# Attention step of a fused kernel: masked minimum of negated, scaled scores; cosine product read from PSUM; low value products issued behind the next head's scores

**Profiler page.** How to read it: one execution, slowest core, us unless ns; L and a number is a source line. 1 busy time by engine, 2 the same in 40 slices (tenths; PEclk the granted TensorE clock), 3 DMA queues, 4 the chain that set the end, 5 groups by cost and what they waited for, 6 DMA issues and landing times. The chain is left out here.

```text
span 1402.1 us, 28460 instructions
## 1 busy us (share of the span) xinstructions
PE 1310.0 (93%) x7280; PEld 1074.7 (77%) x7280; DVE 1134.7 (81%) x2469; ACT 847.9 (60%) x2123; POOL 846.5 (60%) x982
## 2 busy tenths in 40 slices
PE   5976999999999999999999999999999999999969
PEld 4765878778887877788787878878777777878747
DVE  6455888888888888888888888888888887889754
ACT  5224666676666667666666766666666666666610
POOL 3307666666666666667666666666666666666220
PEclk9997999999999999999999999999999999999989
DMA  7244333322333333233333323333332333332041
GB/s 280 97 136 134 109 112 112 103 96 90 108 108 112 112 103 99 88 107 108 112 112 103 98 89 107 108 112 112 103 102 87 109 105 112 112 103 76 6 124 61
DMA packets 77268, 149.61 MB, mean 107 GB/s; under 512 B 10816, under 2 KB 31680, under 8 KB 76992
## 3 DMA queue, kind: packets, MB, share of 16 engines
q1 hardware_dynamic: 64960, 115.80, 25.5%
q0 software_dynamic: 12288, 33.57, 7.5%
HBM read 138.32 MB, written 11.01 MB: 107 GB/s over the span
## 5 line engine op out<-in xcount | busy, mean ns | idle before, releaser
L891 ACT ACTIVATE prob<-prob,neg_top,r_q 128x640 f32<-128x640 f32 x256 | 235.7, 921 | 327.8 <-DVE neg_top L990 326.4
L801 POOL DMA_INDIRECT kv<-in_kv,rows x256 | 264.0, 1031 | 107.3 <-issue 54.5
L974 DVE TENSOR_TENSOR pt_lo<-ps,pt_hi 128x512 fp32r<-128x512 f32 x320 | 218.7, 683 | 31.8 <-ACT pt_hi L887 31.5
L983 DVE CUSTOM_DVE_ANT_0 prob<-ps,mask 128x640 f32<-128x640 f32 x256 | 207.6, 811 | 7.3 <-PE ps L288 2.9
L1101 PE MATMUL ps<-cst,prob 128*128 128x128 f32 x1280 | 195.6, 275 | 2.7 <-DVE prob L1003 2.2
L887 ACT ACTIVATE pt_hi<-ps 128x512 fp32r<-128x512 f32 x320 | 188.7, 590 | 12.1 <-PE ps L1101 11.4
L286 PE MATMUL ps<-w_hi,xs 128*128 (+1 forms) x512 | 181.2, 354 | 13.9 <-DVE w_lo L966 12.0
L1101 PEld LDWEIGHTS ps<-cst,prob 128*128 128x128 f32 x1280 | 154.5, 140 | 45.4 <-DVE prob L1003 11.4
L286 PE MATMUL ps<-kt_hi,qt_hi 128*128 128x320 f32 x512 | 181.5, 354 | 4.1 <-DVE top L983 3.3
L287 PE MATMUL ps<-w_lo,xs 128*128 (+1 forms) x512 | 175.0, 342 | 0.0
L288 PE MATMUL ps<-w_hi,xs 128*128 (+1 forms) x512 | 174.8, 341 | 0.0
(11 more groups left out here) (241 smaller groups left out, 3073.8 us busy)
## 6 DMA issues: line engine op xcount, KB each, us to landing
xs<-x_split SPq DMA_DIRECT2D x64, 512.0 KB, 3.3
mask<-mask_tab SPq DMA_DIRECT2D x64, 320.0 KB, 3.9
w_raw<-in_att_w SPq DMA_DIRECT2D x63, 320.0 KB, 2.9
rope<-rope_tab SPq DMA_DIRECT2D x64, 256.0 KB, 3.6
kv<-in_kv,rows POOLq DMA_INDIRECT x256, 3.0
prob<-in_att_w SPq DMA_DIRECT2D x1, 2560.0 KB, 12.9
mask_tab<-mask_part SPq DMA_DIRECT2D x8, 320.0 KB, 2.2
x<-in_x SPq DMA_DIRECT2D x2, 1024.0 KB, 8.2
```

The source lines that it names most:

```text
L801: pool.indirect_dma_start(kv[p][:, j, :], None, t["kv"], bass.IndirectOffsetOnAxis(ap=rows[p][:, j:j + 1], axis=0)).then_inc(kv_in[p], 16)
L891: act.activation(prob[:, i.parity, h, :], prob[:, i.parity, h, :], ACT.Exp, bias=neg_top[:, h:h + 1], scale=r_q[i.parity][:, h:h + 1], acc ...
L974: dve.tensor_tensor(out, ps[:, bank, 0:width], hi_part.bitcast(F32), ALU.subtract).then_inc(lo_done, 1)
L983: dve.tensor_tensor_reduce(prob[:, p, h, :].rearrange("p (a k) -> p a k", a=2), ps[:, BANK_S + 2 * (h % 2):BANK_S + 2 * (h % 2) + 2, 0:KEY ...
```

**Timings so far.**

| | before |
|---|---|
| time, median of 3 runs (range) | 1407.61 us (1406.3 to 1408.17) |
| span of the profiled execution | 1402.1 us |
| TensorE matmul busy (PE) | 1310.0 us, 93% |
| VectorE busy (DVE) | 1134.7 us, 81% |
| ScalarE busy (ACT) | 847.9 us, 60% |
| GpSimd busy (POOL) | 846.5 us, 60% |
| 700 to 1000 us: PE, DVE, ACT, POOL busy | 290.5, 258.8, 200.0, 200.5 us of 300 |
| L1137, third value product (PE) | 320 of them, busy 139.3 us, idle before them 36.0 us, released by pt_lo of L974 (DVE) |
| L983, masked maximum (DVE) | 256 of them, busy 207.6 us, 811 ns each |
| L990, maximum times norm, 128x1 (DVE) | 256 of them, busy 158.6 us, 620 ns each |
| L1018, cosine product (DVE) | 64 of them, busy 111.4 us, 1740 ns each |
| L891, exponential (ACT) | 256 of them, busy 235.7 us, 921 ns each |

**Task.**

```python
# q: 32 heads of 128, k and v: 8 heads; x (8, 128, 512); 512 cached keys, gathered by page, and 128 new ones
q = rope(rmsnorm(x @ Wq.T, q_norm_w), pos)     # t * rsqrt(mean(t*t) + 1e-6) * w
k = rope(rmsnorm(x @ Wk.T, k_norm_w), pos)
v = x @ Wv.T
k_all, v_all = concat([k_cache[block_table], k]), concat([v_cache[block_table], v])
scores = einsum('bqhd,bkhd->bhqk', q, repeat(k_all, 4)) * (1 / sqrt(128))
scores = where(valid, scores, -1e30)
o = einsum('bhqk,bkhd->bqhd', softmax(scores), repeat(v_all, 4))
att = o.reshape(8, 128, 4096) @ Wo.T
```

**Modification.** The normed query is no longer scaled after the product. The norm weight of the queries is negated once, so the scores come out negated; the scale (1/sqrt(128) folded into the norm's power) is applied in the masked operation, which now multiplies, adds a positive mask and takes the row minimum. The exponential then uses a constant scale of -1 and the minimum as bias, and the 128x1 product between the two (L990) and the two scalings L1073 and L1074 are gone. The next query's cosine product reads the projection in PSUM instead of its copy in SBUF, and the key and value projection, which reuses that bank, waits for the product instead of the copy. On TensorE the third matmul of each value product, which needs the low probabilities, is issued after the following head's scores (blocks 0 to 2), after the key and value projection (block 3) or after the turning of the queries (block 4).

```diff
@@
 GW = QW + KVW + OW
 CHUNK = GW // SEQS
 LW = CT * (DM + P)
-SCALE = 1.0 / float(np.sqrt(P))
-MASKED = -1e30
+MASKED = 1e30
+RMS_EPS = P * 1e-6
 
 
 TWO_PI_1 = 6.28125
@@
     def tables(self, dve, link):
 
         dve.wait_ge(self.trig, 2)
+        link(dve.tensor_scalar(self.normw[:, 0:P], self.normw[:, 0:P], -1.0, None, ALU.mult))
         link(dve.tensor_scalar(self.turns[:, :, :], self.sin[:, :, :], -1.0, None, ALU.mult))
         for j in range(4):
             if j >= 2:
@@
         ssq_q, ssq_k = sb("ssq_q", [P, QPK]), sb("ssq_k", [P, 1])
         rms_q, rms_k = sb("rms_q", [P, QPK]), sb("rms_k", [P, 1])
         minus_half = sb("minus_half", [P, QPK])
-        r_q, neg_r_q = pair("r_q", [P, QPK]), pair("neg_r_q", [P, QPK])
+        r_q = pair("r_q", [P, QPK])
         qt_hi, qt_lo = sb("qt_hi", [P, QPK * P], F32R), sb("qt_lo", [P, QPK * P], F32R)
         kt_hi, kt_lo = sb("kt_hi", [P, KEYS], F32R), sb("kt_lo", [P, KEYS], F32R)
         v_hi, v_lo = pair("v_hi", [P, KT + 1, P], F32R), pair("v_lo", [P, KT + 1, P], F32R)
-        top, neg_top = sb("top", [P, QPK]), sb("neg_top", [P, QPK])
+        least = sb("least", [P, QPK])
         den, inv = sb("den", [P, QPK]), sb("inv", [P, QPK])
         pt_hi, pt_lo = pair("pt_hi", [P, DM], F32R), pair("pt_lo", [P, DM], F32R)
         ot_hi, ot_lo = sb("ot_hi", [P, DM], F32R), sb("ot_lo", [P, DM], F32R)
...
@@
 
                     pool.wait_ge(q_squared, n.times(1, 1))
                     if not n.first:
-                        pool.wait_ge(q_scaled, n.times(1))
+                        pool.wait_ge(q_rms, n.times(1))
                     held(pool, pool_held)
-                    pool.tensor_scalar(rms_q[:, :], ssq_q[:, :], 1.0 / P, 1e-6, ALU.mult, ALU.add).then_inc(q_mean, 1)
+                    pool.tensor_scalar(rms_q[:, :], ssq_q[:, :], RMS_EPS, None, ALU.add).then_inc(q_mean, 1)
                     pool.wait_ge(q_mean, n.times(1, 1))
-                    pool.tensor_tensor(rms_q[:, :], rms_q[:, :], minus_half[:, :], ALU.pow).then_inc(q_rms, 1)
+                    if i.off >= 1 or not isinstance(i.trip, int):
+                        pool.wait_ge(maxed, n.times(4, -4))
+                    pool.tensor_tensor(r_q[n.parity][:, :], rms_q[:, :], minus_half[:, :], ALU.pow).then_inc(q_rms, 1)
                 if more:
                     gather(m, range(KT - 2, KT) if cur else range(KT))
 
@@
                 act.activation(out, ps[:, bank, 0:width], ACT.Copy).then_inc(hi_done, 1)
 
             def softmax_exp(i, h):
-                act.wait_ge(biased, i.times(4, h + 1))
-                act.activation(prob[:, i.parity, h, :], prob[:, i.parity, h, :], ACT.Exp, bias=neg_top[:, h:h + 1],
-                               scale=r_q[i.parity][:, h:h + 1], accum_out=den[:, h:h + 1]).then_inc(expd, 1)
+                act.wait_ge(maxed, i.times(4, h + 1))
+                act.activation(prob[:, i.parity, h, :], prob[:, i.parity, h, :], ACT.Exp, bias=least[:, h:h + 1],
+                               scale=-1.0, accum_out=den[:, h:h + 1]).then_inc(expd, 1)
 
             def body(i, prev, cur, nxt):
                 n = i.plus(1)
@@
                     act.wait_ge(q_done, n.times(1, 1))
                     if not n.first:
                         act.wait_ge(q_sin, n.times(1))
-                        act.wait_ge(q_cos, n.times(1))
                         act.wait_ge(q_squared, n.times(1))
                     act.activation(q_raw[:, :], ps[:, BANK_P, :], ACT.Copy).then_inc(q_copied, 1)
                 if prev:
@@
                 p = i.parity
                 if h == 0:
                     dve.wait_ge(mask_in[p], i.half(1) * 16)
-                    dve.wait_ge(q_scaled, i.times(1, 1))
+                    dve.wait_ge(q_rms, i.times(1, 1))
                 dve.wait_ge(s_done, i.times(4, h + 1))
+                if not i.first:
+                    dve.wait_ge(expd, i.times(4, h - 3))
                 held(dve, dve_held)
                 dve.tensor_tensor_reduce(prob[:, p, h, :].rearrange("p (a k) -> p a k", a=2),
                                          ps[:, BANK_S + 2 * (h % 2):BANK_S + 2 * (h % 2) + 2, 0:KEYS // 2],
-                                         mask[p][:, :].rearrange("p (a k) -> p a k", a=2), 1.0, -3.0e38, ALU.add, ALU.max,
-                                         top[:, h:h + 1]).then_inc(maxed, 1)
-                dve.wait_ge(maxed, i.times(4, h + 1))
-                if not i.first:
-                    dve.wait_ge(expd, i.times(4, h - 3))
-                dve.tensor_tensor(neg_top[:, h:h + 1], top[:, h:h + 1], neg_r_q[p][:, h:h + 1], ALU.mult).then_inc(biased, 1)
+                                         mask[p][:, :].rearrange("p (a k) -> p a k", a=2), r_q[p][:, h:h + 1], 3.0e38, ALU.add, ALU.min,
+                                         least[:, h:h + 1]).then_inc(maxed, 1)
 
             def invert(i, h):
                 dve.wait_ge(expd, i.times(4, h + 1))
@@
                     if not n.first:
                         dve.wait_ge(turned, turn_no(i.plus(-1), QUERIES) + 1)
                     cosine = rope[n.parity][:, 0:P].unsqueeze(1).broadcast_to([P, QPK, P])
-                    dve.tensor_tensor(q_a[:, :].rearrange("p (h d) -> p h d", h=QPK), q_raw[:, :].rearrange("p (h d) -> p h d", h=QPK),
+                    dve.tensor_tensor(q_a[:, :].rearrange("p (h d) -> p h d", h=QPK), ps[:, BANK_P, :].rearrange("p (h d) -> p h d", h=QPK),
                                       cosine, ALU.mult).then_inc(q_cos, 1)
                 if prev:
                     lo(i, 2, pt_lo[0][:, :], DM, pt_hi[0][:, :])
@@
                         dve.wait_ge(summed, i.times(1, -1))
                     here = att[:, ds(i.plus(-1).times(1) % SEQS, 1), :].rearrange("p a n -> p (a n)")
                     dve.tensor_tensor(here, ps[:, BANK_P, :], here, ALU.add).then_inc(summed, 1)
-                if nxt:
-
-                    dve.wait_ge(q_rms, n.times(1, 1))
-                    if i.off >= 1 or not isinstance(i.trip, int):
-                        dve.wait_ge(expd, n.times(4, -4))
-                    dve.tensor_scalar(r_q[n.parity][:, :], rms_q[:, :], SCALE, None, ALU.mult)
-                    dve.tensor_scalar(neg_r_q[n.parity][:, :], rms_q[:, :], -SCALE, None, ALU.mult).then_inc(q_scaled, 1)
 
             run(dve, body)
 
@@
                     ins = mm3(pe, out, (qt_hi[:, q], qt_lo[:, q]), (kt_hi[:, k], kt_lo[:, k]), True, True)
                 ins.then_inc(s_done, 1)
 
-            def values(i, j):
+            def values_hi(i, j):
 
                 v = 1 - i.parity
                 if j == 0:
                     pe.wait_ge(v_lo_done, i.times(1, 0))
                     if not (isinstance(i.trip, int) and i.off == 1):
                         pe.wait_ge(o_lo_done, i.times(1, -1))
-                out, p_hi, p_lo = ps[:, BANK_O, :], pt_hi[j % 2][:, :], pt_lo[j % 2][:, :]
                 pe.wait_ge(hi_done, turn_no(i, j) + 1)
-                pe.matmul(out, v_hi[v][:, j, :], p_hi, start=(j == 0), stop=False)
-                pe.matmul(out, v_lo[v][:, j, :], p_hi, start=False, stop=False)
+                for part in (v_hi, v_lo):
+                    pe.matmul(ps[:, BANK_O, :], part[v][:, j, :], pt_hi[j % 2][:, :], start=(j == 0 and part is v_hi), stop=False)
+
+            def values_lo(i, j):
+
                 pe.wait_ge(lo_done, turn_no(i, j) + 1)
-                pe.matmul(out, v_hi[v][:, j, :], p_lo, start=False, stop=(j == KT)).then_inc(pv_done, 1)
+                pe.matmul(ps[:, BANK_O, :], v_hi[1 - i.parity][:, j, :], pt_lo[j % 2][:, :],
+                          start=False, stop=(j == KT)).then_inc(pv_done, 1)
 
             def output_hi(base):
 
@@
                         pe.wait_ge(summed, i.times(1, -1))
                     project(n, qkv_base, 0, DM, ps[:, BANK_P, :], q_done)
                 if prev:
-                    values(i, 0)
+                    values_hi(i, 0)
+                if cur:
+                    scores(i, 1)
+                if prev:
+                    values_lo(i, 0)
                     turn_probs(i, 2)
-                if cur:
-                    scores(i, 1)
-                if prev:
-                    values(i, 1)
+                    values_hi(i, 1)
+                if cur:
+                    scores(i, 2)
+                if prev:
+                    values_lo(i, 1)
                     turn_probs(i, 3)
-                if cur:
-                    scores(i, 2)
-                if prev:
-                    values(i, 2)
+                    values_hi(i, 2)
+                if cur:
+                    scores(i, 3)
+                if prev:
+                    values_lo(i, 2)
                     turn_probs(i, 4)
-                if cur:
-                    scores(i, 3)
+                    values_hi(i, 3)
                 if nxt:
                     if not cur:
                         pe.wait_ge(first_lo_done, 5)
-                    pe.wait_ge(q_copied, n.times(1, 1))
```

(30 more changed lines are left out.)

**Predicted.** TensorE was taken as the bound, losing about 1.0 us a step to waits; a ScalarE and VectorE chain would leave 0.43 us times 62 steps, 27 us, giving 1381 us, range 1356 to 1397 us.

**After the run.** New time over old: 0.957, so faster.

The changed kernel takes 1347.92 us (median), against 1406.95 us for the kernel before: a ratio of 0.957, 95% interval 0.954 to 0.960, 59 us less. The forecast was 1381 us with 1356 to 1397 us as the range. The direction was right, the gain more than twice the 27 us of the sum.

A forecast was written before the change was run, and what follows sets the result against it.

The forecast's parts named there:

- the 27 us of the sum: Forecast gain: last high copy of a step starting about 0.43 us earlier, times 62 steps, giving 1381 us.
- TensorE is the bound and its waits for low probabilities cost about 1.0 us a step: Attention stage: TensorE idles for little but the third value product's wait, 0.52 us lost twice per 18.7 us step.
- an upper bound of some 64 us: Most the change could gain: about 1.0 us of TensorE waits per step over 62 full steps.
- the change removes these waits by putting scores ahead of them: One head's scores, 0.99 us on TensorE, go ahead of each third value product, so both waits of a step should go.
- a second limit, the chain of ScalarE and VectorE behind the last turn: Gapless from last probability copy to next step's first turn; copy starts 0.4 to 0.45 us earlier instead of 1.0.
- The way to a slower kernel: Fourth head's scores wait for second head's masked minimum (shared banks); chain slips 0.4 us a step, about 1433 us; slower 0.07.
- brings the first exponential forward, and with it the query copy and the cosine product: VectorE loses L990 (158.6 us in all, four per step) and two tiny scalings, so these start earlier; no separate gain given.

**Why the prediction missed: right direction, gain too small by half.**

**The main cause of the measured outcome** is VectorE's part: the scaled minimum, which removes the 128x1 product between the masked operation and the exponential, and the cosine product from PSUM. VectorE's part alone, in TensorE's old order, takes 1306 us, 7.0% less than before. There the removal of the 128x1 product counts most: the scaled minimum alone gives 1313 us, and putting the 128x1 product back into the 1306 us kernel, waited for, brings it to 1368 us. In the new order the two halves stand in for each other: from 1442 us with the order alone, the cosine product alone leads to 1378 us, the minimum alone to 1351 us, both to 1348 us, and the 128x1 product put back into the whole change costs 13 to 17 us. TensorE's new order gives nothing: alone it makes the kernel 2.3% slower (1442 us), and on top of VectorE's part it costs 42 us (1306 to 1348 us). The 59 us gained are some 100 us from VectorE less 42 us from the order.

**That TensorE is the bound and its waits for low probabilities cost about 1.0 us a step** held. With VectorE's part alone TensorE was busy for 300.00 of 300 us, from 700 to 1000 us, and a step took 17.29 instead of 18.86 us (means from 400 to 1000 us). Of this 1.6 us the third value products give 0.9 us: their five distances from the product before sum to 2.08 us a step before and to 1.16 us there. The matmuls behind the two that waited give 0.2 us more, so the two waits were worth 1.1 us, close to the forecast's 1.0 us. The other 0.5 us lie elsewhere in the step: distances between matmuls around the first turn (0.23 us) and ahead of the query projection (0.16 us) were longer than they had to be, and the forecast did not count them. So "an upper bound of some 64 us" was too low: VectorE's part alone gained 100 us.

**That the change removes these waits by putting scores ahead of them** was the wrong reason. VectorE's part makes the low probabilities early enough without it: recorded idle time before the third value product is 36.0 us before and 0.6 us with VectorE's part alone.

**That a second limit, the chain of ScalarE and VectorE behind the last turn, would eat part of the gain** was the right mechanism; it is the term that was mis-sized. The forecast let the last high copy start 0.43 us earlier, left the chain from it to the next step's first turn at its length, and so came to 27 us. Means over some 30 steps from 400 to 1000 us: the copy starts 14.65 us into the step before and 14.06 us after, 0.59 us earlier; from the copy to the next step's first turn it takes 4.21 us before and 3.82 us after, 0.39 us less. The two together are the 0.98 us of the step, 59 us in all. The copy comes earlier than forecast because the last turn starts 0.3 us later (13.12 us into the step before, 13.42 us after) and not 0.5 us. In the chain, two exponentials of 0.82 instead of 0.92 us give half of the 0.39 us; the forecast left them at their old length. The rest, by the distances between starts: the first of the two follows the copy after 0.50 instead of 0.60 us (in the step shown of the kernel before, its 128x1 product took 0.62 us and ended at 815.23 us, and the exponential started at 815.26 us), and from the last exponential to the reciprocal behind it there are 0.94 instead of 1.15 us, twice what the shorter exponential explains: before, the reciprocal stood on VectorE behind another normalisation. So the forecast put at nothing what VectorE's part does to this chain. What each of these pieces is worth by itself was not tried.

**The same chain shows what the order costs.** With VectorE's part alone the last high copy starts 12.90 us into the step, with the new order on top of it 14.06 us: the order puts a whole block of scores, 1.0 us, in front of the last turn. TensorE then waits for the probabilities at the next step's first turn: the distance from the turning of the keys and values to that turn is 0.44 us without the new order and 0.75 us with it, and from that turn to the output product 0.35 and 0.56 us, 0.5 of the 0.6 us by which the steps differ (17.29 and 17.87 us). The forecast had this sum in hand (0.52 us of stall gone, 0.99 us of scores added) and did not ask what the step would be without the added scores.

**The way to a slower kernel** (the fourth scores waiting for the second masked operation, 0.4 us a step, about 1433 us) is what the order does by itself: 72.8 us of that wait, 1442 us. It did not come about in the whole change because VectorE's part brings the second masked operation forward: it starts 12.69 us into the step with the order alone and 11.26 us with the whole change. Either half of that part is enough for this. Order and cosine product together took 1378 us with 4.3 us of that wait left, order and minimum 1351 us with a single such wait of 3.3 us, which the kernel before has too.

**That the removed VectorE work "brings the first exponential forward, and with it the query copy and the cosine product"** was said and given no time of its own. The first exponential starts 8.55 us into the step before and 6.98 us after. The reason is one product of 128x1 that took 1.70 us in the step shown and 1.61 us in the mean at this place. It ends with GpSimd's split of the weights beside it, which takes 1.57 us. The kernel before:

```profile
806.88 1.70 DVE L990 TENSOR_TENSOR neg_top<-top,neg_r_q 128x1 f32<-128x1 f32 x1
...
806.99 1.57 POOL L808 TENSOR_TENSOR w_lo<-w_raw,w_hi 128x640 f32 x1
...
808.62 0.92 ACT L891 ACTIVATE prob<-prob,neg_top,r_q 128x640 f32<-128x640 f32 x1 [3.24 <-DVE neg_top L990]
```

The start of the exponential is not all of it, though. In the new order the product put back cost 13 us with nobody waiting for it and 17 us with the exponential waiting, which cannot be told apart. So at least the 13 us come through VectorE's time alone; what the wait adds is not isolated, because with it the normalisation fell from 814 to 554 ns. In the old order the product was only tried waited for; what its 62 us owe to the wait and what to VectorE's time stays open.

**Why the cosine product gives so little in the end.** Alone it is worth 37 us, on top of the minimum 6 us in the old order and about 3 us in the new, which is within the noise. Cosine product and minimum relieve the same waits, and with the minimum alone, in the old order, TensorE is already busy for 300.00 of the 300 us from 700 to 1000. Their gains do not add.

**What to carry to other kernels.**

When one engine waits for another, first make the thing it waits for come earlier, and only then reorder around what is left: each part of a bundled change should be priced alone, as here one part cost 42 us inside a change that gained 59. When work is moved in front of a wait, follow what stands behind it too: the block of scores that hid 0.5 us of wait delayed the last turn of the step, and with it the next step, by its own 1.0 us. And a tiny operation between two engines is not priced by its size: the 128x1 product took 1.70 us beside GpSimd in the step shown against 0.16 us alone, and put back it cost 1.0 us a step in the old order and 0.2 to 0.3 us in the new one.

**What the runs showed of the hardware.**

A VectorE operation beside a GpSimd one can take several times its own duration, and when that operation is removed the delay can fall on the next one. The same cosine product takes 1.78 us from SBUF and 0.68 us from PSUM, each beside GpSimd's sine product (with only the cosine product read from PSUM the two overlap in 62 of 64 steps, and the cosine product takes 0.68 to 0.69 us in all of them). The 128x1 product takes 0.16 us alone and 1.70 us beside the split of the weights. In the changed kernel the normalisation, 0.55 us elsewhere, can be held instead (in this step the cosine product starts only when the sine product is over):

```profile
808.85 1.59 POOL L809 TENSOR_TENSOR w_lo<-w_raw,w_hi 128x640 f32 x1
...
809.80 2.23 DVE L1003 TENSOR_SCALAR prob<-prob,inv 128x640 f32<-128x640 f32 x1
810.38 1.29 POOL L829 TENSOR_TENSOR q_b<-q_raw,rope 128x512 f32<-128x512 f32 x1
811.96 0.68 DVE L1018 TENSOR_TENSOR q_a<-ps,rope 128x512 f32<-128x512 f32 x1
```

Its mean is 794 ns after, and 554 ns both before and in the kernel with the product put back in the old order, where the product took the delay (782 ns) instead. It is no plain exchange: with the product put back in the new order and nobody waiting, the product took 716 ns and the normalisation 814 ns.

Which of the two engines starts first decides who is held. With the scaled minimum alone the cosine product reads SBUF in every step; these are two of its steps:

```profile
791.73 1.33 POOL L829 TENSOR_TENSOR q_b<-q_raw,rope 128x512 f32<-128x512 f32 x1 [0.18 <-ACT q_raw L914]
791.84 1.77 DVE L1019 TENSOR_TENSOR q_a<-q_raw,rope 128x512 f32<-128x512 f32 x1
...
809.26 0.69 DVE L1019 TENSOR_TENSOR q_a<-q_raw,rope 128x512 f32<-128x512 f32 x1
809.30 1.81 POOL L829 TENSOR_TENSOR q_b<-q_raw,rope 128x512 f32<-128x512 f32 x1 [0.37 <-ACT q_raw L914]
```

The two cases come in turn. In 32 steps the sine product started first, most often by about 0.1 us: it took 1.3 us in most of them and the cosine product 1.77 us. In 30 steps it started 0.03 us later: it took 1.8 us and the cosine product 0.69 us. In the kernel before, the sine product was first in 59 of 64 steps. This is why the cosine product is shorter with the minimum alone, though its edit does not touch it.

The Trainium skill, page "SBUF — State Buffer", section "Who interferes with whom", says that VectorE and GpSimd share one pair of SBUF ports held for a whole instruction, and that a VectorE operation with two SBUF inputs contends with a GpSimd operation that reads SBUF while one with a single SBUF input does not, unless it runs in a two-port mode. The trace agrees for the cosine product, whose second input left SBUF and whose duration fell from 1.78 to 0.68 us, and for the 1.70 us of the 128x1 product. It fits the 2.23 us of the normalisation, which reads one SBUF tensor, only if that ran in such a mode, which no run here settles.
